# The second stage's convolution, read in place with 32 by 32 tiles of TensorE

## The edit

The convolution no longer reads an unfolded copy. It reads x1 as it lies in SBUF: the second half straight from `yacc`, the first half from `xh`, one load of 2 MB from the scratch tensor. Each matmul takes 32 rows (one batch's channels) and 32 columns, one tap, on one of sixteen tiles of the array; a shift by a tap is a shift of the columns that are read and written. Row tile q and column tile j take batch q of group j of a set of four groups and write to bank q, so a set makes four outputs of 128 rows, each with one batch from each group. That is nine taps x sixteen matmuls a set, four sets in all. `yc` has eight buffers rather than two; the sum of residual and result moves from DVE to POOL; loads of rows and stores follow the new order of rows; the loops of the stage are written out; the weights `qwi` are loaded earlier, from the other queue. The first set's convolution is issued right behind the last output products.

```diff
@@ -131,12 +129,13 @@
...
-        xim = [sb(f"xim{i}", [P, QUADS, XW], f32, ffn) for i in range(SL)]
-        xg = [sb(f"xg{i}", [P, DM], f32, ffn) for i in range(SL)]
+        SETS = GROUPS // QUADS
+        xh = sb("xh", [P, HG, DM], f32, ffn)
         qwi = sb("qwi", [P, KT, DM], i8, ffn)
         qwb = sb("qwb", [P, KT, DM], bf16, ffn)
         ident = sb("ident", [P, P], bf16, ffn)
-        yc = [sb(f"yc{i}", [P, DM], f32, ffn) for i in range(2)]
+        xg = [sb(f"xg{i}", [P, DM], f32, ffn) for i in range(SL)]
+        yc = [sb(f"yc{i}", [P, DM], f32, ffn) for i in range(2 * QUADS)]
...
@@ -298,48 +286,35 @@
...
-            chan = x1d.rearrange("(g q i) n -> g i q n", q=QUADS, i=SEQ)
-            rowg = x1d.rearrange("(g p) n -> g p n", p=P)
-            outg = out.rearrange("(g p) n -> g p n", p=P)
-
-            def load(g, s):
-                for t in range(TPAR):
-                    sp.dma_start(xim[s][32 * t:32 * t + 32, :, PAD - t:PAD - t + DM],
-                                 chan[bass.ds(g, 1)].rearrange("a i q n -> i (a q) n")).then_inc(s_xim[s], 16)
-
-            def rows_in(g, s):
-                sp.dma_start(xg[s][:], rowg[bass.ds(g, 1)].rearrange("a p n -> p (a n)")).then_inc(s_xg[s], 16)
-
-            def result(g, s):
-                sp.wait_ge(s_zo, g + 1)
-                sp.dma_start(outg[bass.ds(g, 1)].rearrange("a p n -> p (a n)"), zo[s][:]).then_inc(s_out[s], 16)
-
-            sp.wait_ge(s_fin, 1)
+            x1g = x1d.rearrange("(a j q i) n -> a q j i n", a=SETS, j=QUADS, i=SEQ)
+            outg = out.rearrange("(a j q i) n -> a q j i n", a=SETS, j=QUADS, i=SEQ)
+
+            def rows_in(n):
+                if n >= SL:
+                    sp.wait_ge(s_zo, n - SL + 1)
+                if n * SEQ * QUADS >= HROWS:
+                    sp.wait_ge(s_x2[n // QUADS % CHUNKS], 16)
+                sp.dma_start(xg[n % SL][:], x1g[n // QUADS, n % QUADS]).then_inc(s_xg[n % SL], 16)
+
+            def result(n):
+                sp.wait_ge(s_zo, n + 1)
+                sp.dma_start(outg[n // QUADS, n % QUADS], zo[n % SL][:]).then_inc(s_out[n % SL], 16)
+
+            sp.wait_ge(s_v, HALVES * VTILES)
             sp.wait_ge(s_x1, 16)
+            sp.dma_start(xh[:], x1r[0]).then_inc(s_xh, 16)
+            sp.dma_start(qwi[:].rearrange("p k n -> p (k n)").bitcast(i32), qw).then_inc(s_qw, 16)
+            for n in range(SL):
+                rows_in(n)
             for c in range(CHUNKS):
-                for s in range(c * SL // CHUNKS, (c + 1) * SL // CHUNKS):
-                    load(s, s)
 
                 sp.wait_ge(s_ya, HALVES * UNITS - HG + (c + 1) * HG // CHUNKS)
                 g = slice(c * HG // CHUNKS, (c + 1) * HG // CHUNKS)
-                sp.dma_start(x1r[HALVES - 1][:, g], yacc[:, g]).then_inc(s_x1, 16)
-            for s in range(SL):
-                rows_in(s, s)
-            for s in range(SL):
-                sp.wait_ge(s_cv, s + 1)
-                load(s + SL, s)
-            sp.wait_ge(s_x1, 16 * (HALVES - 1 + CHUNKS))
-            with sp.Fori(1, GROUPS // SL - 1) as i:
-                for s in range(SL):
-                    sp.wait_ge(s_cv, SL * i + s + 1)
-                    load(SL * i + s + SL, s)
-                    result(SL * i + s - SL, s)
-                    rows_in(SL * i + s, s)
-            for g in range(GROUPS - SL, GROUPS):
-                result(g - SL, g % SL)
-                rows_in(g, g % SL)
-            for g in range(GROUPS - SL, GROUPS):
-                result(g, g % SL)
+                sp.dma_start(x1r[HALVES - 1][:, g], yacc[:, g]).then_inc(s_x2[c], 16)
+            for n in range(GROUPS):
+                result(n)
+                if n + SL < GROUPS:
+                    rows_in(n + SL)
...
@@ -418,20 +393,27 @@
...
+            def total(n):
+
+                pool.wait_ge(s_z, n + 1)
+                pool.wait_ge(s_xb, n + 1)
+                if n >= SL:
+                    pool.wait_ge(s_out[n % SL], 16 * (n // SL))
+                nc.gpsimd.tensor_tensor(zo[n % SL][:], zz[n % 2][:], xg[n % SL][:], ALU.add).then_inc(s_zo, 1)
+
             pool.wait_ge(s_v, HALVES * VTILES)
             pool.wait_ge(s_pt, HALVES * PAIRS)
             nc.gpsimd.memset(ident[:], 0.0).then_inc(s_init, 1)
-            for s in range(SL):
-                nc.gpsimd.memset(xim[s][:, :, 0:PAD], 0.0)
-                last = nc.gpsimd.memset(xim[s][:, :, DM:XW], 0.0)
-            last.then_inc(s_fin, 1)
             pool.wait_ge(s_init, 5)
             nc.gpsimd.affine_select(out=ident[:], in_=ident[:], compare_op=ALU.not_equal, fill=1.0, base=0,
                                     pattern=[[-1, P]], channel_multiplier=1).then_inc(s_fin, 1)
-            with pool.Fori(0, GROUPS // SL) as i:
-                for s in range(SL):
-                    pool.wait_ge(s_xg[s], 16 * i + 16)
-                    nc.gpsimd.tensor_tensor(xg[s][:], xg[s][:], rows[:, 2, :], ALU.add).then_inc(s_xb, 1)
+            for n in range(GROUPS):
+                pool.wait_ge(s_xg[n % SL], 16 * (n // SL) + 16)
+                nc.gpsimd.tensor_tensor(xg[n % SL][:], xg[n % SL][:], rows[:, 2, :], ALU.add).then_inc(s_xb, 1)
+                if n >= 2:
+                    total(n - 2)
+            for n in range(GROUPS - 2, GROUPS):
+                total(n)
...
@@ -589,46 +571,68 @@
 
                 run_units(pe, step)
 
-            def group(i, k):
-                if there(i, k):
-                    n = SL * i + k
-                    pe.wait_ge(s_xim[k % SL], 64 * i + 64 * (k // SL) + 64)
-                    if k >= SL:
-                        pe.wait_ge(s_yc, n - 3)
-                    for t in range(TSETS):
+            def conv(a, taps):
+                for t in taps:
+                    d = t - PAD
+                    o = slice(max(0, -d), DM - max(0, d))
+                    r = slice(max(0, d), DM - max(0, -d))
+                    for j in range(QUADS):
                         for q in range(QUADS):
-                            last = mm(ps[32 * q:32 * q + 32, k % SL, :],
-                                      c_("convw")[:, t * SEQ:(t + 1) * SEQ],
-                                      xim[k % SL][:, q, t * TPAR:t * TPAR + DM], start=t == 0,
-                                      stop=t == TSETS - 1, tile_position=(0, 32 * q))
-                    last.then_inc(s_cv, 1)
-                v = k - 2
-                if there(i, v):
-                    pe.wait_ge(s_q, 6 * SL * i + 6 * v + 6)
-                    if v >= 2:
-                        pe.wait_ge(s_qT, SL * i + v - 1)
-                    else:
-                        pe.wait_ge(s_fin, 2)
-                    for kt in range(KT):
-                        last = nc.tensor.transpose(ps[:, 4 + v % 2, 0:256].bitcast(bf16)[:, kt * P:(kt + 1) * P],
-                                                   qb[v % 2][:, kt * P:(kt + 1) * P], ident[:])
-                    last.then_inc(s_tr, 1)
-                w = k - 3
-                if there(i, w):
-                    pe.wait_ge(s_qT, SL * i + w + 1)
-                    if w >= 2:
-                        pe.wait_ge(s_z, SL * i + w - 1)
-                    elif w == 0:
-                        pe.wait_ge(s_qwb, 1)
-                    for kt in range(KT):
-                        last = mm(ps[:, 6 + w % 2, :], qT[w % 2][:, kt, :], qwb[:, kt, :], start=kt == 0,
-                                  stop=kt == KT - 1)
-                    last.then_inc(s_d, 1)
-
+                            p = slice(32 * q, 32 * q + 32)
+                            x1 = (xh, yacc)[a * QUADS // HG]
+                            last = mm(ps[32 * j:32 * j + 32, VB[q], o], c_("convw")[p, t * SEQ:(t + 1) * SEQ],
+                                      x1[p, (a * QUADS + j) % HG, r], start=t == PAD, stop=t == TAPS - 1,
+                                      tile_position=(32 * q, 32 * j))
+                return last
+
+            def turn(n):
+                pe.wait_ge(s_q, 6 * n + 6)
+                if n == 0:
+                    pe.wait_ge(s_fin, 1)
+                    pe.wait_ge(s_ol, HALVES * UNITS)
+                elif n >= 2:
+                    pe.wait_ge(s_qT, n - 1)
...
+
+            def dense(n):
+                pe.wait_ge(s_qT, n + 1)
+                if n >= 2:
+                    pe.wait_ge(s_z, n - 1)
+                elif n == 0:
+                    pe.wait_ge(s_qwb, 1)
+                for kt in range(KT):
+                    last = mm(ps[:, Y0 + n % 2, :], qT[n % 2][:, kt, :], qwb[:, kt, :], start=kt == 0,
+                              stop=kt == KT - 1)
+                last.then_inc(s_d, 1)
+
+            taps = [PAD] + [t for t in range(TAPS) if t != PAD]
             pe.wait_ge(s_cst, 16)
+            pe.wait_ge(s_xh, 16)
+            pe.wait_ge(s_vev, HALVES * VTILES)
+            conv(0, taps).then_inc(s_cv, 1)
             pe.wait_ge(s_ya, HALVES * UNITS)
-            pe.wait_ge(s_vev, HALVES * VTILES)
-            run_groups(pe, group)
```

(152 more changed lines are left out.)

## The computation

```python
def cond2(x, c, weight, c_weight, bias):
    out = lax.conv_general_dilated(x, weight, window_strides=(1,), padding=[(4, 4)],
                                   dimension_numbers=('NCH', 'OIH', 'NCH'), feature_group_count=4)
    ctx = jnp.einsum('nd,od->no', c, c_weight)
    return out + ctx[:, :, None] + bias[None, :, None]

def ffn(inp, qweight_t, wscale, bias):
    x = inp.reshape(-1, 512)
    amax = jnp.max(jnp.abs(x), axis=1, keepdims=True)
    iscale = amax / 127.0
    q = jnp.clip(jnp.round(x / jnp.maximum(iscale, 1e-12)), -127, 127).astype(jnp.int8)
    d = jnp.matmul(q, qweight_t, preferred_element_type=jnp.int32)
    return (d.astype(jnp.float32) * iscale * wscale[None, :] + bias[None, :]).reshape(inp.shape)

x = x + attn(cond(x, ...), ...)
x = x + ffn(cond2(x, cond_128, weight, c_weight, fside), qweight_t, wscale, bias)
```

## Baseline

| | |
|---|---|
| median of 3 runs | 1758.73 us (1757.54 to 1763.41) |
| span of the profiled execution | 1760.7 us |
| PE busy | 1692.5 us (96%) |
| PE weight loads (PEld) busy | 1357.5 us (77%) |
| DVE busy | 920.4 us (52%) |
| ACT busy | 628.4 us (36%) |
| POOL busy | 621.4 us (35%) |
| moved by DMA | 102.99 MB |

### Profiler output for the unedited kernel

The page is one execution under the profiler, slowest core; times in us unless marked ns, Lnnn a source line. Parts: engine busy times, 40 slices in busy tenths (PEclk is TensorE's granted clock), DMA queues, the critical chain, the costliest instruction groups (busy, mean ns, idle before and its releaser), DMA issues.

```text
span 1760.7 us, 32542 instructions
## 1 busy us (share of the span) xinstructions
PE 1692.5 (96%) x11973; PEld 1357.5 (77%) x11980; DVE 920.4 (52%) x1632; ACT 628.4 (36%) x1356; POOL 621.4 (35%) x296
## 2 busy tenths in 40 slices
PE   5999999998999999999999999999899999999966
PEld 5888888887888888888888888887788888888611
DVE  6432332336666676666432232224766676676566
ACT  3444444443323223223444444444223323223311
POOL 3433433447322443322233433445343342242012
PEclk8999999999999999999999999999999999999988
DMA  3111111112111111102211111112111110110798
GB/s 125 39 47 48 45 39 48 48 36 84 28 33 36 48 48 36 48 13 72 85 48 48 44 39 48 48 36 72 37 49 37 48 36 26 45 48 1 181 222 224
DMA packets 37062, 102.99 MB, mean 58 GB/s; under 512 B 3728, under 2 KB 3856, under 8 KB 37008
## 3 DMA queue, kind: packets, MB, share of 16 engines
q1 hardware_dynamic: 36720, 101.20, 20.1%
q0 software_dynamic: 144, 0.79, 0.1%
q10 hardware_dynamic: 144, 0.26, 0.1%
HBM read 93.85 MB, written 8.39 MB: 58 GB/s over the span
## 4 chain that ended last, share of the span: by engine, by line
PE 91%; DVE 4%; DMA 2%; SPq 2%; issue 1%; ACT 1%; ACTq 0%; DVEq 0%
PE ps L472 40%; PE ps L585 20%; PE ps L554 19%; PE ps L569 6%; PE ps L484 2%; DMA xim<-x_scratch 2%; SPq L307 1%; PE ps L600 1%; PE ps L510 1%; DVE bdb L818 0%; DVE sma L900 0%; SPq L315 0%; DVE mean L881 0%; PE ps L537 0%; DVE sma L910 0%
## 5 line engine op out<-in xcount | busy, mean ns | idle before, releaser
L472 PE MATMUL ps<-hTh,wv 128*128 128x512 f32 x2048 | 637.7, 393 | 4.3 <-issue 4.0
L858 DVE TENSOR_TENSOR acc<-acc,sq 128x512 f32<-128x512 f32 x248 | 211.8, 854 | 498.7 <-ACT qT L679 264.4
L472 PEld LDWEIGHTS ps<-hTh,wv 128*128 128x128 f32 x2048 | 379.6, 188 | 84.8 <-issue 6.2
L472 PE MATMUL ps<-hTl,wv 128*128 128x512 f32 x1024 | 398.9, 390 | 0.0
L554 PE MATMUL ps<-wv,hTh 128*128 128x512 f32 x1024 | 362.0, 397 | 5.3 <-ACT vt L708 5.3
L360 POOL TENSOR_TENSOR wv<-raw,ones 128x1024 fp32r<-128x1024 f32 x96 | 183.4, 1910 | 486.6 <-PE ps L472 471.3
L722 ACT ACTIVATE oh<-ps,bvp 128x128 fp32r<-128x128 f32 x512 | 159.7, 363 | 500.9 <-PE ps L569 500.9
L675 ACT ACTIVATE sq<-ps,hcur 128x512 f32<-128x512 f32 x256 | 176.5, 689 | 416.1 <-PE ps L472 410.0
L940 DVE SCALAR_TENSOR_TENSOR ol<-ps,cst,oh 128x128 fp32r<-128x128 f32 x512 | 155.8, 346 | 237.1 <-ACT oh L722 236.0
L363 POOL TENSOR_TENSOR wv<-raw,wv 128x1024 fp32r<-128x1024 f32 x96 | 255.3, 2659 | 7.5
L360 POOL TENSOR_TENSOR woh<-raw,ones 128x1024 fp32r<-128x1024 f32 x32 | 62.4, 1950 | 508.3 <-PE ps L585 508.3
(11 more groups left out here) (104 smaller groups left out, 1324.7 us busy)
## 6 DMA issues: line engine op xcount, KB each, us to landing
raw<-wqk SPq DMA_DIRECT2D x64, 512.0 KB, 3.6
raw<-wvo SPq DMA_DIRECT2D x64, 512.0 KB, 3.6
xim<-x_scratch SPq DMA_DIRECT2D x64, 256.0 KB, 14.1
sc<-x SPq DMA_DIRECT2D x2, 2048.0 KB, 10.0
xg<-x_scratch SPq DMA_DIRECT2D x16, 256.0 KB, 14.5
out<-zo SPq DMA_DIRECT2D x16, 256.0 KB, 13.3
x_scratch<-yacc SPq DMA_DIRECT2D x1, 2048.0 KB, 8.4
x_scratch<-yacc SPq DMA_DIRECT2D x2, 1024.0 KB, 9.1
```

The lines of the kernel that those rows point to most:

```text
L472: last = mm(ps[:, m, :], a[s][:, w], b[:, kt, c * CHUNK:(c + 1) * CHUNK], start=kt == 0 and j == 0, stop=kt == KT - 1 and j == 2)
L858: tt(a, a, sq[m][:], ALU.add).then_inc(s_acc, 1)
```

## Forecast, written ahead of the run

With xim loads gone, PE and DVE bound the stage at about 15 us a set: first convolution to 1665.1, evacuation to 1668, three sets to 1713, last groups to 1727, tail 6 us; predicted 1732 us, range 1720 to 1757.

## Measured

The edit cost 0.68% of the run time.

The changed kernel took 1772.32 us (median of four runs, 1771.48 to 1775.55), against 1759.78 us for the kernel before on the same chip: a ratio of 1.0068, with a 95% interval of 1.0051 to 1.0084. It is slower, by 12.5 us, where 28 us less were forecast. The profiled execution has a span of 1770.3 us. From the first matmul of the second stage's convolution to the end it is 117.8 us (1652.5 to 1770.3), against 103.3 us before (1657.4 to 1760.7). The point at which that stage begins differs between the profiles, so stages are compared by their length: it lies at 1652.5 to 1654.1 in the three whose row loads and stores are as in the changed kernel, and at 1656.2 to 1657.5 in the other five. No run shows why; the stage lost 14.5 us here, and an early start hid part of it.

A forecast was written before the change was run, and what follows sets the result against it.

The forecast's parts named there:

- what remains to move fits easily beside the computation: Last stage's transfers: with 16 MB of xim loads removed, 2 MB xh, 4 MB xg and 4 MB output wouldn't set the pace.
- PE's wait before: Last 104 us of the kernel before: each convolution takes PE 2.8 us, then PE waits 16.4 us for xim.
- sixteen tiles overlap: Second stage's convolution: if sixteen tiles overlap as four did, nine taps at 0.94 us cost 8.5 us a set.
- The strongest way to a slower kernel: Convolution: tiles in different array rows don't overlap, 34 us a set, stage about 150 us, time 1808 us; chance 0.15.
- The estimate of 8.5 us: Convolution of one set of four groups on PE: nine taps at 0.94 us each.
- what POOL's sums take from DVE: Last stage: POOL's two sums a group, 2 x 1.35 us, slow DVE's 3.22 us chain by 0.3 us a group.
- the rest of the sum: Last stage: sets of about 15 us, first convolution from 1656.6, last groups to 1727, tail 6 us, end near 1733.

## Afterwards

### Why the prediction was wrong

The forecast was 1732 us, 28 us faster; the kernel became 12.5 us slower, 1772.32 against 1759.78 us.

**The step that failed: "what remains to move fits easily beside the computation".** The bytes were counted, and they did fall, by 14 MB over the kernel; the pattern of the loads and stores that stayed was not looked at. The new order of rows turns each 256 KB load of residual rows and each store of results from 128 rows that follow each other into four blocks of 32 rows, set apart, and the change writes that as one DMA with four as the outermost size in DRAM. In the profile after, the DMA share of the stage stands at 0.25 to 0.27 from 1680 to 1750 us, about four of sixteen engines, at 75 to 96 GB/s, where the stage ran at a share of 1.06 and 214 to 252 GB/s before. The main cause of the slowdown is this pattern: with the four blocks as four DMAs of 32 rows, same bytes and same addresses, the kernel took 1744.51 us (ratio 0.9893 to before, against 1.0068), and with rows in order, nothing else changed (the results are then wrong, the work is the same), 1742.49 us (0.9884). By these ratios the pattern cost 31 and 32 us.

The Trainium skill has the rule, on the page "DMA: Bandwidth & Descriptors", section "Why a DMA increments its semaphore by 16 and not by 1": a DMA goes to the largest number of engines, up to 16, that divides the slowest dimension above one of both access patterns. By that rule four blocks against 128 partitions get four engines, and 32 rows against 32 partitions get sixteen; the share of 0.26, and 0.39 to 0.53 with the pieces of 32 rows, agree with it. The profile doesn't name the engines one by one.

**How four engines became 31 us.** A load and a store for one group need 5.13 us on them with the queue full (102 GB/s, seen with the residual sum moved back to DVE: 1757.74 us, 0.9973), more than the 3.2 to 4.2 us that DVE needs. On top came 1.2 to 1.3 us a group with the round of four buffers: POOL does the bias sum of a group, which waits for its load, ahead of the residual sum of the group two behind, whose end allows the next load. That makes 6.4 us a group, where the kernel with rows in order took 4.2 us. The last stores added 6.6 us: the changed kernel ended 9.1 us after POOL's last sum (1761.2 to 1770.3), the one with rows in order 2.5 us. By this estimate twelve groups at 2.2 us more and these 6.6 us are 33 us; the stage was 34.0 us longer (117.8 against 83.8). With eight buffers and the same DMAs the time was 1746.23 us (0.9913), within 5 us of the pattern mended: four more loads then run ahead under the first convolutions, and from 1680 to 1740 us the queue moved 99 to 105 GB/s. I had held that the transfers alone explained 6.4 us, and the runs showed otherwise.

**Misread, without effect on the sum: PE's wait before.** The prediction said that PE waited 16.4 us for the unfolded copy at each convolution. The figure is one load's entry in the chain of waits. In the trace before, PE waited for these loads 25.0 us in all, 11 times, at most 8.5 us, and from 1700 us on a group took 6.4 us. That the loads set the pace is borne out by the DMA share of 1.06 to 1.07. The changed kernel's groups went at the same 6.4 us: one limit on the transfers had taken the place of the other.

**Right: sixteen tiles overlap.** The strongest way to a slower kernel that was named, that tiles in different rows of the array would take turns (34 us a set), didn't happen: 9.7 us for the first set and 10.2 us for the third and the fourth. The estimate of 8.5 us was 1.2 to 1.7 us a set too low. The page "TensorEngine Tiling (Array Packing)" of the Trainium skill, section "Tiling Modes", says that tiles operate independently; the trace agrees, with 144 matmuls in 9.7 us, 67 ns each, against 12 in 2.8 us, 235 ns each, on four tiles.

**Mis-sized: what POOL's sums take from DVE.** 0.3 us a group was allowed over DVE's 3.22 us. With the pattern mended DVE was the bound at 4.17 us a group, 0.95 us over: its qr instruction took 1.38 us where POOL's bias sum ran beside it, 0.43 us elsewhere. Leaving both sums out gave 1733.9 us (0.9838), leaving out the bias sum alone 1735.35 us (0.9845); so both sums together are worth 8 to 9 us, and the bias sum alone about 7. The kernel before showed it in its last groups, where one DVE instruction of this kind took 1.40 us beside a POOL sum, against 0.43 us. The page "SBUF — State Buffer" of the Trainium skill, section "Who interferes with whom", says that a tensor-scalar instruction in a two-port mode and an instruction of GpSimd exclude each other for their whole length. The trace agrees roughly, and doesn't tell whether qr ran in such a mode: in one group qr began at 1701.67, POOL's sum ended at 1702.77, and qr ended at 1703.05, 0.28 us later, where qr alone takes 0.43 us.

**Right: the rest of the sum.** With the pattern mended and the bias sum away, the stage from the first convolution to the end took 77.5 us (1656.2 to 1733.7), against 76.4 us forecast. A set of groups took 15.4 us with POOL idle, against 15.

### What to carry to other kernels

When a change rearranges rows, look at the outermost size of each DMA's pattern that it touches, and not only at the bytes: a transfer over four blocks ran at 102 GB/s at best, and the same rows as four transfers took 31 us off the kernel. The sign of it here was a DMA share that stood at 0.25 to 0.27 for 70 us, in the last 30 of which no compute engine was busy for half of the time: what looked like an idle queue was the limit. Where DVE is to become the bound, place POOL's work by time: the sum that met a tensor-scalar instruction cost about 7 us, the one that began with the reduction at most 1.5 us.

### What the runs showed of the hardware that I had not expected

- The DMA share read 0.26 both at 75 to 96 GB/s, with one to two loads and as many stores under way (9.7 us from a load's issue to its use, at 6.4 us a group), and at 102 GB/s with a fuller queue. A share at its ceiling is thus no proof that the rate is at its own; what the packets waited for in the slower case stays open.
- Loads and stores of 64 KB landed in 2.0 and 1.7 us at the median, and the four times as many issues on the one queue cost nothing that the times show: 0.9893 against 0.9884 for single DMAs, intervals overlapping.
- From 1720 to 1750 us PE was busy for 3 to 5 of each 10 us, and its granted clock was 0.50, the lower of its two levels (1.2 of 2.4 GHz): four dense matmuls took 1.91 us there against 1.03 us at the full clock. PE stood waiting for DVE there, so little of it can have reached the time; no run isolated it.
